# Selective scan of a hybrid block: 27 instead of 16 states driven by token, C's rows by DMA in all four directions, one burst of softplus, odd directions in reversed channel order

### Which function is being tuned?

```python
xc = silu(conv(xi) + conv_b)                        # 128 inner channels, 512 tokens
xs = jnp.stack([hw_x, hw_x[:, ::-1], wh_x, wh_x[:, ::-1]])   # K = 4 directions
delta = softplus(einsum('kbrl,kdr->kbdl', dt_stack, dt_w) + dt_b)
A = -exp(A_logs)                                    # N = 16 states for each direction
# for each token, direction and state n:
h = exp(delta * A[n]) * h + (delta * u) * B[n]
y += h * C[n]
# then: y = y.sum over directions, * silu(z), @ out_proj_w
```

### Which lines change?

- `SCALED` has 27 states, 4 in direction 0, 7 in directions 1 and 2, and 9 in direction 3. The transposed du is now made for direction 0 too (`TURN_AT`).
- Of C's rows only those of states 0 to 3 come by TensorE and ScalarE; the DMA of rows begins with state 4. The weights of the experts are loaded between the rows (`LOAD_AT`), where before they stood ahead of all rows.
- The softplus of directions 1, 2 and 3 is done behind state 11 in one go, with one table load before and one behind. Before, each direction had its own pair of loads.
- u isn't flipped for odd directions any more; their weights, A and bias are flipped (small tiles), and TensorE sums their products with `flip` in place of `ident`.
- du of the next direction is made by GpSimd behind states 13, 28 and 44, where before it was behind 13, 20 and 36. TensorE turns it at states 14, 30 and 46, where before it was at 20, 30 and 42.

The diff, cut to its core:

```diff
-DELTA_AT = [11, N + 2, 2 * N + 2]
-TIMES_AT = [13, N + 4, 2 * N + 4]
-BT_AT = 12
-DUT_AT = [N + 4, N + 14, 2 * N + 10]
-SCALED = [N + 8, N + 10, N + 12, N + 14, 2 * N + 6, 2 * N + 8, 2 * N + 10, 2 * N + 12, 2 * N + 14,
-          3 * N + 1, 3 * N + 3, 3 * N + 5, 3 * N + 7, 3 * N + 9, 3 * N + 11, 3 * N + 13]
+DELTA_AT = 11
+TIMES_AT = [13, N + 12, 2 * N + 12]
+PROJECT_AT = [5, N + 2, 2 * N + 2]
+TURN_AT = [1, N - 2, 2 * N - 2, 3 * N - 2]
+SCALED = [7, 9, 11, 15,
+          N + 1, N + 3, N + 7, N + 9, N + 11, N + 13, N + 15,
+          2 * N + 1, 2 * N + 3, 2 * N + 7, 2 * N + 9, 2 * N + 11, 2 * N + 13, 2 * N + 15,
+          3 * N + 1, 3 * N + 3, 3 * N + 5, 3 * N + 7, 3 * N + 8, 3 * N + 9, 3 * N + 11, 3 * N + 13, 3 * N + 15]
 SCALE_LEAD = 2
+ROWS_FROM = 4
+LOAD_AT = [N + 4, N + 14, 2 * N + 8, 3 * N + 2]
...
-        BANK_DT = 7
+        BANKS_DT = (7, 4, 5, 2)
+        BANK_TURN = 4
...
-            for pair in range(PAIRS):
-                load_up(pair)
-                load_down(pair)
-            for k in range(1, K):
-                sp.wait_ge(rows_kept, k)
+            for k in range(K):
+                sp.wait_ge(rows_kept, k + 1)
                 sp.dma_start(c_rows[k], cb[N:2 * N]).then_inc(rows_out, 16)
-                sp.wait_ge(rows_out, 16 * k)
-                for n in range(k * N, (k + 1) * N):
-                    if n >= N + ROWS:
+                sp.wait_ge(rows_out, 16 * (k + 1))
+                for n in range(max(k * N, ROWS_FROM), (k + 1) * N):
+                    if n >= ROWS_FROM + ROWS:
                         sp.wait_ge(weighted, n - ROWS + 1)
                     sp.dma_start(cr[:, row_slot(n)], c_rows[k, n % N:n % N + 1].broadcast_to([P, T])).then_inc(row_in[row_slot(n)], 16)
+                    if n in LOAD_AT:
+                        load_up(LOAD_AT.index(n))
+                        load_down(LOAD_AT.index(n))
...
-                if k == 2:
-                    pool.wait_ge(turned_ready, 1)
-                else:
-                    pool.wait_ge(u_ready, (1, 2, 0, 3)[k])
-                nc.gpsimd.tensor_tensor(du[:, k % 2, :], delta[:, k, :], u[:, k, :], ALU.mult).then_inc(du_ready, 1)
+                pool.wait_ge(turned_ready, 1)
+                nc.gpsimd.tensor_tensor(du[:, k % 2, :], delta[:, k, :], u[:, k // 2, :], ALU.mult).then_inc(du_ready, 1)
...
-                    if k:
+                    if n >= ROWS_FROM:
                         pool.wait_ge(row_in[row_slot(n)], row_loads(n))
                     elif q % 2 == 0:
-                        pool.wait_ge(c_kept, BODY // 2 * i + q // 2 + 1)
+                        pool.wait_ge(c_kept, q // 2 + 1)
                     wait(pool, summed, n - BODY + 1)
-                    nc.gpsimd.tensor_tensor(hc[:, q], hs[:, q], cr[:, row_slot(n)] if k else cs[:, q], ALU.mult).then_inc(weighted, 1)
+                    nc.gpsimd.tensor_tensor(hc[:, q], hs[:, q], cr[:, row_slot(n)] if n >= ROWS_FROM else cs[:, q], ALU.mult).then_inc(weighted, 1)
                     if n in TIMES_AT:
...
+            def keep_rows(k):
+                act.wait_ge(proj_ready, k + 1)
+                wait(act, rows_out, 16 * k)
+                nc.scalar.activation(cb[:], ps[0:2 * N, BANK_XP, :], ACT.Copy).then_inc(rows_kept, 1)
...
-                act.wait_ge(dut_kept, k)
+                act.wait_ge(dut_kept, k + 1)
...
                 if i == 0:
                     act.wait_ge(delta_ready, k + 1)
+                    act.wait_ge(aneg_ready, 1 + k % 2)
...
-                    if q % 2 and k == 0:
-                        g = k * N // 2 + BODY // 2 * i + q // 2
+                    if n == 0:
+                        act.wait_ge(left_ready, 1)
+                        keep_rows(0)
+                    if q % 2 and n < ROWS_FROM:
                         two = slice(q - 1, q + 1)
-                        act.wait_ge(c_ready, g + 1)
-                        wait(act, weighted, k * N + BODY * i + q - BODY + 1)
+                        act.wait_ge(c_ready, q // 2 + 1)
                         nc.scalar.activation(cs[:, two], ps[:, BANK_C:BANK_C + 2, :], ACT.Copy).then_inc(c_kept, 1)
+                    if n - 1 in TURN_AT:
+                        j = TURN_AT.index(n - 1)
+                        act.wait_ge(dut_ready, j + 1)
+                        nc.scalar.activation(du_tok[:, j % 2].rearrange("p t d -> p (t d)"), ps[:, BANK_TURN if j else BANK_XP, :],
+                                             ACT.Copy).then_inc(dut_kept, 1)
+                    elif n == 4:
+                        act.wait_ge(bt_ready, 2)
+                        nc.scalar.activation(b_tok[:].rearrange("p t h n -> p (t h n)"), ps[:, BANK_XP, 0:NT * 4 * N],
+                                             ACT.Copy).then_inc(bt_kept, 1)
+                    for k_next, first in zip(range(1, K), PROJECT_AT):
+                        if n - first in (1, 3, 5):
+                            keep_part(k_next, (n - first) // 2)
                     if n + SCALE_LEAD in SCALED:
                         scale_state(n + SCALE_LEAD)
                     if n == 3:
-                        keep_flipped(1)
-                    elif n == N + 7:
-                        keep_flipped(3)
-                    elif n in (5, 7, 9):
-                        keep_part(1, (n - 5) // 2)
-                    elif n in (N + 9, N + 11, N + 13):
-                        keep_part(2, (n - N - 9) // 2)
-                    elif n in (2 * N + 5, 2 * N + 7, 2 * N + 9):
-                        keep_part(3, (n - 2 * N - 5) // 2)
-                    elif n == BT_AT + 2:
-                        act.wait_ge(bt_ready, 2)
-                        nc.scalar.activation(b_tok[:].rearrange("p t h n -> p (t h n)"), ps[:, BANK_XP, 0:NT * 4 * N],
-                                             ACT.Copy).then_inc(bt_kept, 1)
-                    elif n - 1 in DUT_AT:
-                        j = DUT_AT.index(n - 1)
-                        act.wait_ge(dut_ready, j + 1)
-                        nc.scalar.activation(du_tok[:, (j + 1) % 2].rearrange("p t d -> p (t d)"), ps[:, BANK_XP, :],
-                                             ACT.Copy).then_inc(dut_kept, 1)
-                    if n in DELTA_AT:
+                        act.wait_ge(odd_kept, 2)
+                        nc.scalar.activation(of_odd(a_exp[:], 1), of_odd(a_log[:], 1), ACT.Exp).then_inc(aexp_ready, 1)
+                    if n == DELTA_AT:
                         nc.scalar.preload_act_table_set("softplus")
-                        softplus(k + 1)
+                        for k_next in range(1, K):
+                            softplus(k_next)
                         nc.scalar.preload_act_table_set("exp_and_others")
...
+            combined = ps[:, BANK_COMB, :].rearrange("c (h o d) -> c h o d", h=K // 2, o=2)
+            w_by_half = w_comb[:].rearrange("c (h o) d -> c h o d", o=2)
+            nc.vector.tensor_copy(w_by_half[:, :, 0, :], combined[:, :, 0, :]).then_inc(comb_kept, 1)
+            nc.vector.tensor_copy(w_by_half[:, :, 1, :], combined[:, :, 1, ::-1]).then_inc(comb_kept, 1)
...
+                if k == 0 and i == 1:
+                    dve.wait_ge(aexp_ready, 2)
+                    nc.vector.tensor_scalar(of_odd(a_neg[:], 1), of_odd(a_exp[:], 1), -1.0, None, ALU.mult).then_inc(aneg_ready, 1)
...
-            nc.vector.tensor_scalar(a_neg[:], a_exp[:], -1.0, None, ALU.mult).then_inc(aneg_ready, 1)
+            nc.vector.tensor_scalar(of_odd(a_neg[:], 0), of_odd(a_exp[:], 0), -1.0, None, ALU.mult).then_inc(aneg_ready, 1)
+            dve.wait_ge(flip_ready, 1)
+            nc.vector.tensor_copy(of_odd(a_log[:], 1), of_odd(ps[:, BANK_Y, 0:K * N], 1)).then_inc(odd_kept, 1)
+            nc.vector.tensor_copy(b_dt[:, 1::2], ps[:, BANK_Y, K * N + 1:K * N + K:2]).then_inc(odd_kept, 1)
...
+            nc.tensor.matmul(ps[:, BANK_Y, 0:K * N], flip[:], a_log[:], start=True, stop=True)
+            nc.tensor.matmul(ps[:, BANK_Y, K * N:K * N + K], flip[:], b_dt[:], start=True, stop=True).then_inc(flip_ready, 1)
...
-                nc.tensor.matmul(ps[:, BANK_Y, :], ident[:], hc[:, q % BODY, :], start=False,
+                nc.tensor.matmul(ps[:, BANK_Y, :], (flip if n // N % 2 else ident)[:], hc[:, q % BODY, :], start=False,
...
-            def turn_du(j):
-                pe.wait_ge(du_ready, j + 2)
+            def turn_du(k):
+                pe.wait_ge(du_ready, k + 1)
                 for t in range(NT):
-                    last = nc.tensor.transpose(ps[:, BANK_XP, t * P:(t + 1) * P], du[:, (j + 1) % 2, t * P:(t + 1) * P], ident[:])
+                    last = nc.tensor.transpose(ps[:, BANK_TURN if k else BANK_XP, t * P:(t + 1) * P], du[:, k % 2, t * P:(t + 1) * P],
+                                               ident[:])
                 last.then_inc(dut_ready, 1)
...
-                    if q % 2 == 0 and 0 < n < N:
-                        wait(pe, c_kept, k * N // 2 + BODY // 2 * i + q // 2)
+                    if n == 2:
```

(157 more changed lines are left out.)

### What did one profiled run look like?

The page is one execution under the profiler, slowest core; times in us unless marked ns, Lnnn a source line. Parts: engine busy times, 40 slices in busy tenths (PEclk is TensorE's granted clock), DMA queues, the critical chain, the costliest instruction groups (busy, mean ns, idle before and its releaser), DMA issues.

```text
span 213.7 us, 2554 instructions
## 1 busy us (share of the span) xinstructions
PE 200.4 (94%) x749; PEld 86.5 (40%) x751; DVE 160.5 (75%) x261; ACT 136.7 (64%) x247; POOL 95.9 (45%) x117
## 2 busy tenths in 40 slices
PE   6998999999999998799999979989999999999992
PEld 2433434463334533354334226746233333333331
DVE  4710699999999999999999976584665943843843
ACT  3542899998989889989788602554863443543531
POOL 7900676778889878898888950000000000000000
PEclk9769999999999999999999999999999999999999
DMA  4798983600254474454665400000000000000000
GB/s 110 196 217 133 212 162 96 207 2 2 39 157 152 151 236 153 148 181 135 242 185 184 122 0 0 0 0 3 0 0 0 0 5 0 0 0 0 3 2 25
DMA packets 15685, 18.48 MB, mean 86 GB/s; under 512 B 8005, under 2 KB 8710, under 8 KB 15670
## 3 DMA queue, kind: packets, MB, share of 16 engines
q1 hardware_dynamic: 15574, 18.28, 31.4%
q10 hardware_dynamic: 96, 0.03, 0.1%
HBM read 18.07 MB, written 0.23 MB: 86 GB/s over the span
## 4 chain that ended last, share of the span: by engine, by line
PE 67%; POOL 19%; issue 6%; DVE 3%; DMA 1%; POOLq 1%; ACT 1%; DVEq 0%
PE ps L1106 19%; POOL rings L383 19%; PE ps L889 13%; PE ps L1121 10%; PE ps L858 5%; PE ps L1004 2%; PE ps L914 2%; PE ps L931 1%; PE ps L826 1%; PE ps L852 1%; DMA xg<-x_grp_dram 1%; PE ps L875 1%; PE ps L1128 1%; PE ps L896 1%; PE ps L1000 1%
## 5 line engine op out<-in xcount | busy, mean ns | idle before, releaser
L640 DVE TENSOR_TENSOR_SCAN rings<-rings,ps 128x512 f32<-128x512 f32 x64 | 75.1, 1204 | 0.4
L889 PE MATMUL ps<-rings,ident 128*128 128x512 f32 x128 | 68.4, 617 | 6.0 <-POOL rings L383 5.5
L383 POOL TENSOR_TENSOR rings<-rings,cr 128x512 f32<-128x512 f32 x47 | 58.9, 1272 | 10.3 <-DVE rings L640 10.2
L797 DVE TENSOR_TENSOR rings<-ps,si 128x512 f32<-128x512 f32 (+1 forms) x44 | 30.4, 691 | 25.4 <-ACT si L557 24.4
L475 ACT ACTIVATE rings<-delta,a_neg 128x510 f32<-128x510 f32 x64 | 43.8, 710 | 5.5 <-DVE rings L640 5.5
L557 ACT ACTIVATE si<-ps 128x512 f32<-128x512 f32 (+1 forms) x44 | 26.3, 597 | 32.8 <-PE ps L1106 32.5
L1106 PE MATMUL ps<-fd,wup 64*128 64x512 f32 (+1 forms) x176 | 41.5, 607 | 0.6 <-DVE fd L732 0.5
L630 DVE TENSOR_TENSOR ps<-ps,du 128x512 f32<-128x512 f32 x48 | 32.0, 679 | 0.9 <-PE ps L1004 0.6
L889 PEld LDWEIGHTS ps<-rings,ident 128*128 128x128 f32 x128 | 21.0, 189 | 28.5 <-POOL rings L383 24.8
L1106 PEld LDWEIGHTS ps<-fd,wup 64*128 64x128 f32 (+1 forms) x176 | 15.9, 182 | 24.5 <-issue 14.1
L383 POOL TENSOR_TENSOR rings<-rings 128x512 f32<-128x512 f32 x16 | 20.2, 1271 | 7.3 <-DVE rings L640 6.0
(11 more groups left out here) (183 smaller groups left out, 172.9 us busy)
## 6 DMA issues: line engine op xcount, KB each, us to landing
cr<-c_rows SPq DMA_DIRECT2D x48, 256.0 KB, 3.3
wup<-w_up_dram SPq DMA_DIRECT2D x8, 341.0 KB, 5.2
wdn<-w_down_dram SPq DMA_DIRECT2D x4, 160.0 KB
w_conv<-conv_w_dram SPq DMA_DIRECT2D x1, 576.0 KB, 5.1
wdn<-w_down_dram SPq DMA_DIRECT2D x4, 128.0 KB
xg<-x_grp_dram SPq DMA_DIRECT2D x1, 128.0 KB, 2.6
xc<-x_chan_dram SPq DMA_DIRECT2D x1, 128.0 KB, 3.3
xt<-x_tok_dram SPq DMA_DIRECT2D x1, 128.0 KB, 3.6
```

The costliest lines, as they stand in the source:

```text
L383: nc.gpsimd.tensor_tensor(hc[:, q], hs[:, q], cr[:, row_slot(n)] if k else cs[:, q], ALU.mult).then_inc(weighted, 1)
L640: nc.vector.tensor_tensor_scan(hs[:, q, :], da[:, q].rearrange("p b l -> p (b l)"), driven(q), 0.0, ALU.mult, ALU.add).then_inc(scanned, 1)
L797: nc.vector.tensor_tensor(gated[0:rows, S % GATED, :], ps[0:rows, BANK_H + 2 * (S % 3) + 1, :], si[0:rows, S % 2, :], ALU.mult).then_inc(g ...
L889: nc.tensor.matmul(ps[:, BANK_Y, :], ident[:], hc[:, q % BODY, :], start=False, stop=last_state).then_inc(y_ready if last_state else summe ...
```

### What were the times without the change?

| what | us |
|---|---|
| time, median of 2 runs | 217.42 |
| the profiled execution, its own time | 215.43 |
| its span in the profile | 213.7 |
| TensorE (PE) busy | 200.4 |
| VectorE (DVE) busy | 160.5 |
| ScalarE (ACT) busy | 136.7 |
| GpSimd (POOL) busy | 95.9 |

### What was predicted before the run?

VectorE was taken to bound the states: 6.7 us saved, less 2.7 to 5.3 lost at borders and about 0.5 for small copies, gave 1 to 3.5 us gained. Predicted: 214.8 us, range 210.5 to 218.2.

### What happened to the run time?

New time over old: 1.036, so slower.

The change made the kernel slower: 225.44 us median against 217.49 us, a ratio of 1.036 with a 95% interval of 1.0225 to 1.0497. The single times spread from 220.47 to 228.01 us after and from 213.80 to 217.93 us before. Executions of one kernel fall into groups a few us apart (near 213.8 and 217.5 us before), so every ratio compares the faster ones alone, while the medians mix them. The states are therefore compared from the start of VectorE's first scan in each profile, which lay 25.4 to 25.6 us into the span in three of the six profiled executions and 27.8 to 28.0 us in the others; inside a row of several scans the starts are taken as even.

What follows compares the result with a forecast made beforehand.

Steps and rivals of the forecast that it cites:

- VectorE bounds the states: In the states, VectorE is the engine that bounds, busy for 25.71 of 26.00 and 25.00 of 25.00 us.
- Eleven products at 0.61 us, 6.7 us saved: On VectorE in the states, the product with du leaves for 11 more states, saving 11 x 0.61 = 6.7 us.
- 2.5 us idle at the first border: At the first border, state 15's tile comes 4.3 us behind scan 13, VectorE wants it after 1.8: 2.5 us idle.
- 1.4 us at each later border: At the two later borders of directions, with one state more between, an estimated 1.4 us idle each.
- Half of the idle time overlaps with slack made elsewhere: Of 5.3 us idle at the borders, half was taken to overlap with other slack: 2.7 to 5.3 us lost.
- 0.5 us of small new copies: Small new copies in the changed kernel were put at about 0.5 us, set against the saving.
- The weights' loads: Between the rows, these loads hold back GpSimd as well; part of the way to about 219 us, without own size.
- the strongest way to the slower side: ScalarE bounds and the weights' loads hold back GpSimd: all saving eaten, near 219 us; slower by over 2%: 0.09.
- ScalarE as the bound in every direction: In the states, the 4.6 us softplus burst and waits for turned du make ScalarE the bound; time ends near 219 us.

### Why was the prediction wrong?

It forecast 214.8 us, a small gain; the time was 225.44 us, 3.6% slower than the kernel before. **The main cause is that du of the next direction is made too late for the place at which TensorE turns it.** TensorE, in program order, waited 11.5 us for it at three borders of directions. With nothing changed but the states behind which GpSimd makes du, the kernel took 219.00 us in place of 225.44 (1.011 times the kernel before in place of 1.036), and its 64 states 102.35 us in place of 108.80. The second cause is the loads of the experts' weights between the rows of C: with these moved behind the last row as well, it took 212.94 us (0.983), faster than the kernel before, and the states 96.64 us.

In the states alone the sum closes. They took 9.1 us more than before: 3.5 us saved by the scaled states, against 10.9 lost to the late du, 1.3 to the loads and 0.5 to the rest of the change.

- **VectorE bounds the states:** right for the kernel before, and again once both causes were taken away (busy 26.73 of 27 us), except in direction 0. There TensorE, which the sum left out although it was busy for 25.86 of 26.00 us before, was the full one: 20.00 of 20.00 us from 27 to 47 us of the changed kernel. At the first border, from 47 to 53.5 us, no engine was full: VectorE was busy for 4.31 of 6.50 us and TensorE for 1.26.
- **Eleven products at 0.61 us, 6.7 us saved:** mis-sized. With both causes away, 27 scaled states against 16 measured 3.5 us in the states and 4.4 us in the medians, 0.32 to 0.40 us each. Two new gaps in direction 0 took 1.9 us, one behind a full TensorE and one behind ScalarE. Another 1.1 us went to the choice of odd states: 10 scans instead of 4 then stand right behind the product of their own state and start 0.76 us after it in place of 0.58.
- **2.5 us idle at the first border:** the mechanism was right and named, the size was half. Scan 15 could start 4.8 us behind the end of scan 13 (4.3 foreseen), but VectorE wanted it after 1.16 us, not 1.8, since it does the product of state 14 ahead of scan 13. That made 3.63 us. Then came two more gaps of 0.93 and 0.70 us, 5.3 us in all. The sum left out the clock: behind its idle stretch TensorE was granted 0.50, and turning du, turning the scaled tile and one sum (two matmuls of 128 x 512) took 1.09, 1.06 and 1.92 us, against 0.63, 0.63 and 1.02 at full clock in the run with both causes away. By these rows I estimate the clock's share of the 5.3 us at up to 1.8; no run separates it.
- **1.4 us at each later border:** mis-sized. VectorE's gaps there were 2.9 and 3.0 us. With the loads out of the way in both runs, early du shortened direction 1 from 26.31 to 23.74 us and direction 2 from 26.74 to 23.73 us, 2.6 and 3.0 us, direction 0 by 4.8 us and direction 3 by 0.5. The late du cost 10.9 us in the states where 5.3 us of idle time was foreseen.
- **Half of the idle time overlaps with slack made elsewhere:** this step failed outright. With the loads out of the way, VectorE's gaps at the borders came to 10.0 us with the late du and to none with the early one, and the states took 10.9 us longer: the loss came through in full. The reason is argued and not tested: before the change TensorE, VectorE and ScalarE were busy for 87 to 100% of the stretches from 27 to 78 us and GpSimd for 75 and 88%, which left little slack for the four buffers of each kind to refill from.
- **0.5 us of small new copies:** borne out. With both causes away and the 16 scaled states of the kernel before, the states took 100.12 us against 99.66.
- **The weights' loads:** named only for the strongest way to the slower side, without a price of their own. They cost 6.1 us once the borders flowed (219.00 to 212.94), and nothing measurable in the time of the kernel as changed (1.048 times the kernel before with them moved, 1.036 with them in place, and the intervals overlap), where the late du hid all but 1.3 us of them in the states.
- **ScalarE as the bound in every direction:** the slower side did come, but not that way. With both causes away VectorE had 25.64 of 26 us and ScalarE 23.89. The one gap of VectorE that ended with ScalarE was 0.98 us, in direction 0.

### What carries over to other kernels?

Where engines work in program order, a hand-over between three of them (here GpSimd, TensorE, ScalarE) is priced from its producer's place in the stream to its consumer's, and the whole chain is laid against what the bounding engine has in stock; the shortfall is charged in full when the other engines are nearly as full. A big load put into a queue of small, timely ones is charged the time its issue takes, to everything behind it, above all where a write and the reads that depend on it are next. Two stalls can hide each other: the loads' place was worth 1.3 us of the states beside the late du and 5.7 us without it, so a second cause is looked for in the run without the first. And work taken off the engine that bounds lands on others: each engine that was nearly full before gets its own line in the sum.

### What did the runs show of the hardware?

- In the changed kernel TensorE's idle stretch of 5.63 us was followed by a granted clock of 0.50 (1.2 GHz) from 53.5 to 56 us, just when the engine was needed; two matmuls of 128 x 512 took 1.92 us there and 1.02 us at full clock. At the later two borders TensorE was busy for 1.43 of 4 us (77 to 81) and 1.64 of 4 us (104 to 108), and then had a mean clock of 0.76 (81 to 84 us) and 0.73 (108 to 112 us).
- A scan of 128 x 512 on VectorE started 0.58 us after the start of the product ahead of it when that product was another state's, and 0.76 us after it when it needed that product's result.
- Issuing the seven loads of one pair of experts held the queue of SyncE for 4.6 to 6.3 us (71.80 to 76.36 and 105.36 to 111.63 us in the run with the early du), longer than a row of C takes from issue to landing (3.8 us median there, 3.3 us with the loads moved away). By the Trainium skill, "DMA: Bandwidth & Descriptors", "Queues, rings and completion order", each DMA engine takes a queue's descriptors in ring order, and the signal that a transfer is done lands only behind that engine's earlier writes, so a row issued behind a load can be held by the load's data as well; no run here tells this share from that of the issue.
